# A 3x3 convolution of 32 channels in sixteen 32x32 tiles of the array, straight from the padded input, instead of from three stacked copies

## What was changed

Chunk 0 stays as it is. Chunks 1 to 4, forty rows, now come straight from XP: for each of the nine taps, row chunk j (1 to 4) and image b, a matmul with a 32x32 block of `conv_b4` reads the 32 partitions of image b and writes column tile j of bank 1+b. So the output of image b lies in one bank, with its four row chunks on the four groups of partitions, and before it lay with the four images on them. The stacked copies and their semaphores go. All transposes come after the last convolution matmul, in 15 groups (4, 4 and 2 rows of each ten) instead of 13. Banks 0, 1 and 3 are evacuated by VectorE, 2 and 4 by ScalarE, with the sum of the biases computed early on VectorE (`zb`). The view `zs` writes the copies to the same layout of ZT as before. The call for warm-up matmuls that stood behind each of the last three groups of transposes now stands once, behind all of them.

```diff
@@ -151,11 +151,13 @@
         OB = OB.rearrange("p (e k s) -> p e k s", e=2, k=C)
         h2 = H2.rearrange("p (r s) -> p r s", s=HW)
         BHI, BLO = (t.rearrange("p (k s) -> p k s", s=HW) for t in (BHI, BLO))
+        zb = cols(1)
         hn6, hn2, hnd, hnr, hnb = cols(6 * 4), cols(2), cols(2), cols(2), cols(2)
         bn6, bn2, bnd, bnr, bnb = cols(6 * CH), cols(2), cols(2), cols(2), cols(2)
         Z, ZT, T1, YU = regions(0, ZS * ZS, ZS * P, 64 * US, P * US)
         zt = ZT.rearrange("p (m i) -> p i m", i=ZS)
+        zs = ZT.rearrange("p (b m j i) -> p b i j m", b=B, m=C, j=5)[:, :, :, 1:5]
         yu = YU.rearrange("p (e m) -> p e m", e=2)
         PD = arena[:, 0:64 * US]
         V = T1[:, 0:HW * P].rearrange("p (r i e) -> p i e r", r=HW, e=2)
...
@@ -228,7 +229,7 @@
             "gn2_scale", "affine_v", "affine_a", "out_v", "out_p"))
         RING = 6
-        GZ = (ZS + 3) // 4
+        GZ = 15
         GU = 16
         GB = C // 4
         GT = HW // 4
...
@@ -246,9 +247,12 @@
             else:
                 eng.wait_ge(odd, g // 2 + 1)
-        def from_chunk(c):
-
-            return [g for g in range(GZ) if (min(4 * g + 4, ZS) - 1) // ZROWS == c]
+        BY_VECTOR, BY_SCALAR = (0, 1, 3), (2, 4)
+
+        def zrows(g):
+
+            lo = 4 * (g % 3)
+            return g // 3, lo, min(lo + 4, ZROWS)
         def with_relu(n):
...
@@ -271,13 +275,6 @@
             for ky in range(3):
                 eng.dma_start(REP[C * ky:C * (ky + 1), b, lo * ZS:hi * ZS],
                               X1P[C * b:C * (b + 1), ZS * (ky + lo):ZS * (ky + hi)]).then_inc(signal, 16)
-
-        def stack2(eng, signal, part, b):
-
-            lo, n = ZROWS * XS * (1 + 2 * part), 2 * ZROWS * XS
-            for ky in range(3):
-                eng.dma_start(REP[C * ky:C * (ky + 1), b, lo:lo + n],
-                              xpf[C * b:C * (b + 1), XS * ky + lo:XS * ky + lo + n]).then_inc(signal, 16)
         block = ctx.enter_context(nc.Block())
...
@@ -302,10 +299,6 @@
                     stack(sp, stack_in[part], b, lo, hi_row)
             sp.dma_start(pk[4][:, :], packs[4]).then_inc(pack_in[4], 16)
-            for part, chunks in enumerate((4, CH)):
-                sp.wait_ge(xp_ready, chunks)
-                for b in range(B - 1):
-                    stack2(sp, stack2_in[part], part, b)
             sp.wait_ge(x3_ready, NS)
             sp.dma_start(pk[5][:, 0:pack_width(5)], packs[5]).then_inc(pack_in[5], 16)
             dst = out.rearrange("b c h w -> (b c) (h w)")
...
@@ -364,9 +357,6 @@
             pool.wait_ge(boxA_ps, CB)
             pool.memset(XP, 0.0).then_inc(zeroed, 1)
-            for part, chunks in enumerate((4, CH)):
-                pool.wait_ge(xp_ready, chunks)
-                stack2(pool, last2_in[part], part, B - 1)
             pool.wait_ge(pack_in[5], 16)
             pool.wait_ge(boxB_ps, GB)
...
@@ -628,14 +618,18 @@
             def columns(g):
-                k = min(4, ZS - 4 * g)
-                pe.wait_ge(z_ready, (4 * g + k - 1) // ZROWS + 1)
+                part, lo, hi = zrows(g)
+                if part in BY_SCALAR:
+                    pe.wait_ge(z_a, BY_SCALAR.index(part) + 1)
+                else:
+                    pe.wait_ge(z_v, BY_VECTOR.index(part) + 1)
                 if g == 2:
                     pe.wait_ge(zw_sb, 1)
                 if g >= 3:
                     copied(pe, zT_v, zT_a, g - 3)
-                for i in range(4 * g, 4 * g + k):
-                    ins = pe.transpose(ps[0:ZS, 5 + g % 3, blk(i % 4)], Z[:, ZS * i:ZS * (i + 1)], ident)
+                for i in range(lo, hi):
+                    at = ZS * (ZROWS * part + i)
+                    ins = pe.transpose(ps[0:ZS, 5 + g % 3, blk(i - lo)], Z[:, at:at + ZS], ident)
                 ins.then_inc(zT_ps, 1)
...
@@ -646,20 +640,20 @@
                 ins = pe.matmul(bank(0, ZROWS * ZS), wt["conv_b4"][:, blk(tap)], XP[:, ky:ky + ZROWS, kx:kx + ZS],
                                 start=(tap == 0), stop=(tap == 8))
             ins.then_inc(conv_ps, 1)
-            for c in range(1, ZC):
-                pe.wait_ge(stack2_in[(c - 1) // 2], 16 * 3 * (B - 1))
-                pe.wait_ge(last2_in[(c - 1) // 2], 16 * 3)
-                for kx in range(3):
+            pe.wait_ge(xp_ready, CH)
+            for tap in range(9):
+                ky, kx = divmod(tap, 3)
+                for j in range(4):
                     for b in range(B):
-                        src = REP[:, b, XS * ZROWS * c:XS * ZROWS * (c + 1)].rearrange("p (r c) -> p r c", c=XS)
-                        ins = pe.matmul(ps[C * b:C * (b + 1), c, 0:ZROWS * ZS], wt["conv_w"][:, C * kx:C * (kx + 1)],
-                                        src[:, :, kx:kx + ZS], start=(kx == 0), stop=(kx == 2), skip_group_check=True)
-                ins.then_inc(conv_ps, 1)
-                for g in from_chunk(c - 1):
-                    columns(g)
-            for g in from_chunk(ZC - 1):
+                        q = slice(C * b, C * (b + 1))
+                        top = ZROWS * (j + 1) + ky
+                        ins = pe.matmul(ps[C * j:C * (j + 1), 1 + b, 0:ZROWS * ZS], wt["conv_b4"][q, P * tap + C * b:P * tap + C * (b + 1)],
+                                        XP[q, top:top + ZROWS, kx:kx + ZS], start=(tap == 0), stop=(tap == 8), skip_group_check=True)
+                        if tap == 8 and j == 3:
+                            ins.then_inc(conv_ps, 1)
+            for g in range(GZ):
                 columns(g)
-                stay_warm(WARM[17], 4)
+            stay_warm(WARM[17], 4)
             all_copied(pe, zT_v, zT_a, GZ)
             for g in range(GU):
...
@@ -874,6 +868,7 @@
                 for i in range(4 * half, 4 * half + 4):
                     normalise(i, 0, i)
+            dve.tensor_tensor(zb, vec("conv_b"), vec("conv_bias"), ALU.add).then_inc(zb_ready, 1)
             i = VECS.index("ci_b2")
             dve.tensor_scalar(half_b, wt["vec"][:, i:i + 2], 0.5, None, ALU.mult).then_inc(half_ready, 1)
             dve.wait_ge(pack_in[3], 16)
...
@@ -1022,21 +1017,22 @@
             dve.wait_ge(zw_ps, 1)
             dve.tensor_copy(ZW[:, :], ps[:, 7, 0:B * C]).then_inc(zw_sb, 1)
-            def columns(c):
-                for g in from_chunk(c):
-                    if g % 2 == 0:
-                        dve.wait_ge(zT_ps, g + 1)
-                        k = min(4, ZS - 4 * g)
-                        dve.tensor_copy(zt[0:ZS, 4 * g:4 * g + k, :],
-                                        ps[0:ZS, 5 + g % 3, 0:k * P].rearrange("p (i m) -> p i m", m=P)).then_inc(zT_v, 1)
-
-            for c in range(ZC):
+            def columns(g):
+                part, lo, hi = zrows(g)
+                dve.wait_ge(zT_ps, g + 1)
+                if part == 0:
+                    src = ps[0:ZS, 5 + g % 3, 0:(hi - lo) * P].rearrange("p (i m) -> p i m", m=P)
+                    dve.tensor_copy(zt[0:ZS, lo:hi, :], src).then_inc(zT_v, 1)
+                else:
+                    src = ps[0:ZS, 5 + g % 3, 0:(hi - lo) * P].rearrange("p (i j m) -> p i j m", j=4, m=C)
+                    dve.tensor_copy(zs[0:ZS, part - 1, lo:hi], src).then_inc(zT_v, 1)
+
+            n = ZROWS * ZS
+            for c in BY_VECTOR:
                 dve.wait_ge(conv_ps, c + 1)
-                n = ZROWS * ZS
-                dve.tensor_scalar(Z[:, n * c:n * (c + 1)], ps[:, c, 0:n], vec("conv_b"), vec("conv_bias"), ALU.add, ALU.add).then_inc(z_ready, 1)
-                if c >= 1:
-                    columns(c - 1)
-            columns(ZC - 1)
+                dve.tensor_scalar(Z[:, n * c:n * (c + 1)], ps[:, c, 0:n], vec("conv_b"), vec("conv_bias"), ALU.add, ALU.add).then_inc(z_v, 1)
+            for g in range(0, GZ, 2):
+                columns(g)
             n = 4 * US
             for g in range(0, GU, 2):
                 dve.wait_ge(upW_ps, g + 1)
...
@@ -1271,10 +1267,20 @@
                 act.wait_ge(bn_add, c + 1)
                 act.activation(XP[:, 2 + ROWS * c:2 + ROWS * (c + 1), 2:2 + HW], rows(H2[:, px(c)]), ACT.Relu, bias=bnb[:, 0:1]).then_inc(xp_ready, 1)
+            n = ZROWS * ZS
+            act.wait_ge(zb_ready, 1)
+            for c in BY_SCALAR:
+                act.wait_ge(conv_ps, c + 1)
+                act.activation(Z[:, n * c:n * (c + 1)], ps[:, c, 0:n], ACT.Identity, bias=zb).then_inc(z_a, 1)
             for g in range(1, GZ, 2):
+                part, first, end = zrows(g)
                 act.wait_ge(zT_ps, g + 1)
-                k = min(4, ZS - 4 * g)
-                act.activation(zt[0:ZS, 4 * g:4 * g + k, :], ps[0:ZS, 5 + g % 3, 0:k * P].rearrange("p (i m) -> p i m", m=P), ACT.Identity).then_inc(zT_a, 1)
+                if part == 0:
+                    src = ps[0:ZS, 5 + g % 3, 0:(end - first) * P].rearrange("p (i m) -> p i m", m=P)
+                    act.activation(zt[0:ZS, first:end, :], src, ACT.Identity).then_inc(zT_a, 1)
+                else:
```

(11 more changed lines are left out.)

## The computation

```python
# x: (4, 32, 48, 48), w: (32, 32, 3, 3)
p = K - 1                                     # K = 3, so 2 pixels of padding: 50x50 comes out
x = conv_general_dilated(x, w, (1, 1), ((p, p), (p, p)), dimension_numbers=DN)
x = x + b_conv[None, :, None, None]
x = x + bias[None, :, None, None]
x = _sep_pass(x, up_filter, axis=2, up=UP, pad=(PAD[2], PAD[3]), gain=g)    # rows
x = _sep_pass(x, up_filter, axis=3, up=UP, pad=(PAD[0], PAD[1]), gain=g)    # columns
x = jnp.where(x >= 0, x, SLOPE * x) * GAIN
x = _sep_pass(x, down_filter, axis=2, down=DOWN)
x = _sep_pass(x, down_filter, axis=3, down=DOWN)
```

## The kernel as it stood

| | |
|---|---|
| time, median of 3 runs | 343.09 us (341.43 to 343.12) |
| span of the profiled execution | 340.5 us |
| PE busy | 303.7 us, 89% |
| DVE busy | 200.5 us, 59% |
| ACT busy | 141.3 us, 41% |
| chain that ended last | PE 68%, DVE 13%, SPq 6%, DMA 4%, ACT 4% |
| convolution, L655 (chunks 1 to 4), PE | 12.4 us busy, 96 records, 2.6 us idle before, released by DMA |
| ScalarE's copies of transposes, L1277 | 6, mean 1,140 ns |
| DMAs of the stacked copies | 18 from SP's queue, 6 from POOL's, 130 KB each |

### One profiled run, no edit

The page is one execution under the profiler, slowest core; times in us unless marked ns, Lnnn a source line. Parts: engine busy times, 40 slices in busy tenths (PEclk is TensorE's granted clock), DMA queues, the critical chain, the costliest instruction groups (busy, mean ns, idle before and its releaser), DMA issues.

```text
span 340.5 us, 5422 instructions
## 1 busy us (share of the span) xinstructions
PE 303.7 (89%) x2166; PEld 186.6 (55%) x2166; DVE 200.5 (59%) x405; ACT 141.3 (41%) x285; POOL 89.9 (26%) x45
## 2 busy tenths in 40 slices
PE   8889699669989999988799999999899999897870
PEld 6683244557747598973238943334684446453430
DVE  2783133863567654781255365656668863788874
ACT  3732124228552123530124355544666542464243
POOL 9399999970000002003080000000000000001234
PEclk9999799979999999979799999999999999799996
DMA  8269700000000000009900000000000000000003
GB/s 285 82 170 212 261 2 0 3 1 0 0 2 0 2 0 2 2 3 225 269 6 0 2 0 0 3 0 0 2 0 2 1 0 2 2 1 0 2 0 139
DMA packets 3887, 14.32 MB, mean 42 GB/s; under 512 B 956, under 2 KB 1212, under 8 KB 3468
## 3 DMA queue, kind: packets, MB, share of 16 engines
q1 hardware_dynamic: 3480, 12.88, 13.1%
q0 software_dynamic: 384, 1.11, 1.4%
HBM read 5.92 MB, written 1.18 MB: 21 GB/s over the span
## 4 chain that ended last, share of the span: by engine, by line
PE 68%; DVE 13%; SPq 6%; DMA 4%; ACT 4%; issue 2%; POOL 1%; POOLq 0%; DVEq 0%; ACTq 0%
PE ps L692 7%; PE ps L777 5%; PE ps L471 5%; SPq L272 4%; PE ps L780 4%; PE ps L680 4%; PE ps L392 4%; PE ps L655 4%; PE ps L670 3%; PE ps L736 3%; PE ps L707 2%; DMA x_in<-x 2%; SPq L279 2%; PE ps L592 2%; PE ps L713 2%
## 5 line engine op out<-in xcount | busy, mean ns | idle before, releaser
L379 POOL TENSOR_TENSOR arena<-arena,bufs 128x288 f32<-128x288 f32 x8 | 6.4, 798 | 145.0 <-ACT bufs L1335 145.0
L392 PE MATMUL ps<-pack 128*128 128x128 f32 x264 | 37.5, 299 | 0.6 <-DVE arena L941 0.6
L392 PEld LDWEIGHTS ps<-pack 128*128 128x128 f32 x264 | 34.7, 210 | 3.2 <-issue 1.4
L1320 ACT ACTIVATE bufs<-ps 128x384 f32<-128x384 f32 (+1 forms) x42 | 22.2, 536 | 23.5 <-PE ps L777 11.0
L471 PE MATMUL ps<-arena,folded 128*32 128x384 f32 x288 | 26.0, 511 | 3.7 <-DMA arena<-arena 3.1
L1053 DVE SCALAR_TENSOR_TENSOR arena<-ps,bufs 106x424 f32<-106x424 f32 x32 | 19.2, 600 | 15.5 <-ACT bufs L1291 13.5
L692 PE MATMUL ps<-arena,pack 100*106 100x424 f32 x64 | 26.3, 538 | 0.0
L1291 ACT ACTIVATE bufs<-ps 106x424 f32<-106x424 f32 x32 | 16.8, 524 | 17.2 <-PE ps L692 17.2
L1117 DVE TENSOR_SCALAR bufs<-bufs 128x512 f32<-128x512 f32 (+1 forms) x34 | 13.3, 392 | 13.5 <-ACT bufs L1320 13.3
L1098 DVE SCALAR_TENSOR_TENSOR arena<-ps,bufs 128x512 f32<-128x512 f32 (+1 forms) x34 | 20.4, 621 | 0.0
L780 PE MATMUL ps<-arena,pack 128*128 128x384 f32 x48 | 19.3, 543 | 0.0
(11 more groups left out here) (249 smaller groups left out, 643.9 us busy)
## 6 DMA issues: line engine op xcount, KB each, us to landing
arena<-arena SPq DMA_DIRECT2D x12, 200.0 KB, 4.2
arena<-col_boxes SPq DMA_DIRECT2D x18, 130.0 KB, 3.5
pack<-pack_dram SPq DMA_DIRECT2D x1, 1711.0 KB, 7.1
x_in<-x SPq DMA_DIRECT2D x2, 576.0 KB, 5.3
out<-arena SPq DMA_DIRECT2D x3, 384.0 KB, 2.3
pack<-pack_dram SPq DMA_DIRECT2D x1, 1057.0 KB, 9.1
pack<-pack_dram SPq DMA_DIRECT2D x1, 1024.0 KB, 5.4
arena<-arena SPq DMA_DIRECT2D x9, 100.0 KB, 3.0
```

The lines of the kernel that those rows point to most:

```text
L392: pe.matmul(ps[:, at, 0:P], operand, operand, start=True, stop=True)
L1320: act.activation(buf[n % 4][:, 0:w], bank(n % RING, w), ACT.Exp).then_inc(kq_exp, 1)
```

## Forecast, written ahead of the run

The prediction took TensorE as limiting, with 68% of the chain of waits, and all of the gain as on the end-setting path: 343.1 - 5.1 (earlier upsampling) + 0.6 (clock) = 338.6 us, range 335.5 to 344.

## Timing with the edit

Run time went up by 2.5%.

The changed kernel takes 350.0 us (349.01 to 352.75, 4 runs) against 342.26 us of the kernel before (338.85 to 343.12, 4 runs): a ratio of 1.0247, 95% interval 1.0163 to 1.0332, slower by about 2.5%. The profiled execution has a span of 350.6 us at a mean granted clock of 0.925; that of before had 340.5 us at 0.960.

What follows compares the result with a forecast made beforehand.

Steps and rivals of the forecast that it cites:

- a fall while VectorE adds the biases: Transposes behind the convolution: TensorE idles over 1 us during the bias adds, its clock may fall, costing 0.6 us.
- the fall after 2.65 us of waiting for DMAs in the old kernel: Old convolution: after waiting 2.65 us for copies of the padded image, TensorE restarts at half clock.
- the four row groups of the array take turns: Convolution tiles: 72 passes of 0.42 us, 30 us; kernel 360 us; chance of any slower result 0.16.
- The convolution: Chunks 1 to 4 in 32x32 tiles: 18 passes of 0.42 us plus start cost, 8.2 us, 160.9 to 169.1.
- 16 tiles stream at the price of four: Convolution passes: sixteen tiles stream like four column tiles, about 0.42 us a pass.
- from the end of the convolution to the upsampling: Evacuations, transposes and their copies, with 0.9 us of ring waits: from 169.1 us to near 179.2 us.
- the first chunk: Convolution's start: nine matmuls of 7.71 us, 0.86 us a tap, with the tiles following from 160.9 us.
- The gain of the stage: Rebuilt convolution stage: the upsampling starts near 179.2 instead of 184.3 us, 5.1 us earlier.
- the old kernel's 4.26 us as two chunks at half clock: Old convolution after the wait: next two chunks start at half clock, 4.26 us for 24 records against 2.72 warm.

## Looking back

### Why the prediction was wrong

**The main cause.** The forecast was 338.6 us and the kernel took 350.0, beside 342.26 of the kernel before. TensorE's clock falls from 2.4 to 1.2 GHz (granted clock 1.00 to 0.50) 3.2 us into the column upsampling that follows the changed stage, and its 128 narrow matmul records (50 rows, 106 columns) take 19.9 us instead of 11.9; the wide matmuls behind them start at half clock and take 28.2 us instead of 26.3. That is 9.9 us lost, against 3.0 us that the changed stage gained. One part of the change that let it fall is shown: it had dropped six warm-up matmuls of 128x128 (two calls of three) ahead of the upsampling. With these six put back and all else of the change in place the median was 342.6 us, 1.0018 (0.997 to 1.0065) of the kernel before, all ten runs took 341.0 to 344.8 us, and the upsampling took 11.87 us. The fall is a matter of chance: of 14 runs of the changed kernel nine took 349.0 to 353.9 us at a mean clock under 0.94, and five 343.1 to 345.0 us.

**What the prediction said of the clock.** It added 0.6 us for a fall while VectorE adds the biases, modelled on the fall after 2.65 us of waiting for DMAs in the old kernel, and nothing for the clock in the stage behind, though the change dropped warm-up calls there. This is the step that failed, in place and in size. During the bias adds and the whole thin stretch of transposes (171 to 182 us, PE busy 7.28 of 11 us) the clock stayed at 1.00. It fell later, with PE busy 3.00 of 3 us before the fall, and the engine stayed at half through 17 us of unbroken work. With the gaps among the transposes filled by warm-up matmuls three of four runs took 350.5 to 354.5 us, and the traced one of them shows the fall at the same place. So idle gaps alone aren't it. The Trainium skill, "TensorE: Matmul & The Clock Gate", Part 1, "What's actually happening", says that the gate follows how busy the engine has recently been. By the share of time with a matmul in flight the trace doesn't agree: a full busy column stood next to a granted clock of 0.50 here.

**What the runs say of the trigger.** Before, convolution matmuls of 500 columns on 128 rows stood between the transposes until 179 us, and three warm-up calls came with the last ones; the change moves all transposes behind the convolution, drops two of the calls, and makes the convolution of 32x32 tiles. Each row here is a kernel, with its runs whose mean granted clock was under 0.94:

| kernel | runs under 0.94 | their times, us |
|---|---|---|
| the kernel before | 6 of 69 beside the others, 0 of 4 in the first comparison | 353.1 to 355.9 |
| the same with two of the three warm-up calls dropped | 0 of 10 | |
| the same with all transposes behind the convolution | 4 of 10 | 358.0 to 358.7 |
| the same with both | 3 of 10 | 355.7 to 355.8 |
| the whole change | 9 of 14 | 349.0 to 353.9 |
| the whole change, six warm-up matmuls put back | 0 of 10 | |
| the whole change, nine in one block behind the transposes | 0 of 10 | |
| the whole change, gaps among the transposes filled | 3 of 4 | 350.5 to 354.5 |

So the change raised the chance of a low clock, and in the changed kernel nine full-array matmuls at the end of the transposes, in one block or in three, took it away (none of 20 runs). That such work close ahead of narrow matmuls decides in general isn't shown, and three things speak against it. The kernel with the filled gaps had nine of them in its last 3.3 us before the upsampling and had a low clock in three of four runs; the old kernel with its transposes moved had the same nine in the same places and had it in four of ten; and in the traced executions of two kernels that have all transposes behind the convolution the clock held through the whole upsampling (11.84 and 11.87 us) behind just three.

**What stays open.** Which other part of the change, the 32x32 tiles or the order, makes the dropped calls matter. In the old kernel with the transposes moved, the calls made no visible difference (a low clock in four runs of ten with them, in three without), which leaves the tiles a rival: the whole change had it in nine of 14. So few runs don't settle it. Nor is it shown that the kernels without tiles lost the clock in the upsampling at all: those seven runs are 13 to 15 us above the others of their kernels, where the upsampling and the matmuls behind it account for 9.9, the kernel before has such runs too, and none has a trace. Three full-array matmuls after every fourth group inside the upsampling went with a clock of 1.00 in the traced execution and with seven of ten runs at 344.1 to 346.5 us; as the changed kernel kept near 344 us in five of 14 by itself, that isn't clear either.

**The tiles.** The prediction feared most that the four row groups of the array take turns, at 30 us. They don't: sixteen tiles took 0.53 us a pass, where four took 0.42. The Trainium skill says on the same page, Part 3, "Measured speedup vs the span model", that row and column tiling compose to 10.6 times for 16 tiles; the trace agrees that they compose (16 tiles one by one would be 6.7 us by the 0.42 us of a pass, against 0.53).

**The sizes in the stage.** The convolution was put at 8.2 us and took 9.57; the step behind it was that 16 tiles stream at the price of four. For the first passes they do. The count of a window is the records that ran in it, so from the convolution's start on, in the trace of the kernel after (windows, line 650 alone; busy us and count of PE, then PEld):

```profile
161.60:161.77 0.17, 0.12 (x16) 0.12 (x30) 1.00 0.00 0
161.60:162.09 0.49, 0.44 (x16) 0.23 (x32) 1.00 0.00 0
161.60:162.21 0.61, 0.56 (x32) 0.34 (x33) 1.00 0.00 0
161.60:162.50 0.90, 0.85 (x32) 0.34 (x33) 1.00 0.00 0
```

Sixteen records start within 0.12 us, then none until 162.09, and the third pass begins at 162.52: 0.44 and 0.42 us a pass. From the fifth pass on, passes of about 0.58 and of 0.44 us alternate, by the starts of every sixteenth record in the same trace. So it isn't a least time for each record (9.57 us over 288 records is 33 ns, and here sixteen started 7 ns apart); about every second pass waits some 0.15 us more. The weights of the first two passes were loaded ahead, 32 loads within 0.23 us, and later loads come in the midst of the passes; that they are what the long passes wait for is an argument and was not tried.

The other terms: from the end of the convolution to the upsampling it was 10.7 us (171.15 to 181.85), forecast 10.1, and the first chunk took 7.96 us up to the first tile, forecast 7.74. The gain of the stage was forecast at 5.1 us and measured 3.0. The forecast also read the old kernel's 4.26 us as two chunks at half clock; they are the 24 records of one chunk, and the other three took 2.72 us each. The sum doesn't use it.

**And where the clock is kept?** The changed kernel's five such runs took 343.06 to 344.99 us, beside 342.55 us of the kernel before (ratio 1.004, 1.000 to 1.0081), so even there the 3.0 us of the stage do not show. Their mean granted clock is 0.948 to 0.953, where the kernel before had 0.955 to 0.961. A traced execution with nine warm-up matmuls in one block shows one way: the clock fell at the upsampling's end, and the next 12 records took 6.21 instead of 4.52 us. For the changed kernel's own such runs there is no trace, and the place isn't shown. The gain can show: in a traced execution of the change with nine warm-up matmuls between the tiles and the transposes the clock was kept there, and the span was 337.4 us, where the kernel before had 340.5.

### What to carry to other kernels

A change that reorders or drops full-array matmuls ahead of a long run of narrow ones can put the clock of that next stage at stake; look at what warm-up work it removes, and count that stage once at half clock in the range. A busy share of 100% was no assurance here. When times of one kernel fall in two groups, compare how often each group comes, over enough runs of both kernels (the old one had 6 of 69 at the lower clock), and try the cheap remedy (here some 2 us of full-array matmuls ahead of the narrow stage) before judging the rest of a change. One trace with the clock kept proves little when the unedited kernel keeps it in a third of its runs.

### What the runs showed of the hardware that I had not expected

The clock stayed at 1.00 through 11 us in which TensorE was busy for 7.28, and fell to 0.50 in a stretch in which it was busy for 3.00 of 3.00 us. Once fallen it didn't rise in 17 us of gapless narrow matmuls (50 rows, 106 columns), at which point wide ones (100 rows, 424 columns) brought it back within some 4 us; but the same narrow matmuls ran for 11.8 to 11.9 us at full clock in other executions, in two of them behind the same three full-array matmuls. Sixteen 32x32 tiles with 500 float32 columns each took 0.53 us a pass on average: 0.44 and 0.42 us in the first two, and about 0.58 and 0.44 us in turn from the fifth on.
